# One more block through ScalarE and GpSimd: POOLED from 6 to 7 in a two-layer graph kernel

## What was changed

Block 6 now goes the first way as well. ScalarE copies its four banks whole, GpSimd adds the halves, and VectorE's two calls of `add_low` for block 6 are gone. Block 7 stays with VectorE. Conditions that name POOLED follow: the first tiles of block 7 wait for `hi_stored` of block 6 in place of `sum_ready`; `residuals(6)` waits for `added` at 28; the first `store_x1T` waits for `added` at 28 in place of 24; GpSimd's loop of additions runs to tile 27.

```diff
-POOLED = 6
+POOLED = 7
...
             residuals(0)
             asked = spreads(0)
-            add_low(Q - 2, range(0, C - 1))
             normalised(0, asked, range(0, 2))
-            add_low(Q - 2, range(C - 1, C))
             normalised(0, asked, range(2, C))
             residuals(1)
```

## What the kernel has to compute

```python
hidden = x @ W0 + b                        # layer 0
x1 = layernorm(x + (adj != 0) @ hidden / deg[:, None])   # deg: column sums of adj != 0
mx = x1 @ W1                               # layer 1, hyperbolic
XW = tanh(|mx| / |x1| * artanh(|x1|)) * mx / |mx|
gamma = 2 / (1 - sum(XW * XW))
two_mean = (adj @ (gamma * XW)) / (adj @ (gamma - 1))
...                                        # Moebius scaling by adj's row sums, relu between log and exp maps
out = layernorm(x1 + ...)
```

## Baseline

| What | Value |
|---|---|
| Median of 3 runs | 556.41 us (555.87 to 556.49) |
| The profiled execution's own time | 556.35 us |
| Its span, first to last instruction | 554.5 us |
| TensorE busy | 542.0 us |
| VectorE busy | 352.3 us |
| ScalarE busy | 361.8 us |
| GpSimd busy | 120.4 us |
| Granted TensorE clock, mean | 0.994 |

### Profiler output for the unedited kernel

The page is one execution under the profiler, slowest core; times in us unless marked ns, Lnnn a source line. Parts: engine busy times, 40 slices in busy tenths (PEclk is TensorE's granted clock), DMA queues, the critical chain, the costliest instruction groups (busy, mean ns, idle before and its releaser), DMA issues.

```text
span 554.5 us, 9434 instructions
## 1 busy us (share of the span) xinstructions
PE 542.0 (98%) x3406; PEld 493.2 (89%) x3406; DVE 352.3 (64%) x1422; ACT 361.8 (65%) x431; POOL 120.4 (22%) x135
## 2 busy tenths in 40 slices
PE   9999999999999999999999999999999999999992
PEld 7888888888888888888889999999999999999992
DVE  2898987776877766699788850056204565238756
ACT  3655657565656555677787684586646858668885
POOL 3840202020202010122397630031002021022112
PEclk9999999999999999999999999999999999999997
DMA  7979998779999988500015678768877787877681
GB/s 303 403 265 383 403 363 339 297 297 381 375 383 380 356 319 284 203 1 1 1 29 190 239 245 295 295 229 310 296 263 273 269 288 258 313 269 269 242 331 38
DMA packets 22719, 148.07 MB, mean 267 GB/s; under 512 B 2448, under 2 KB 2960, under 8 KB 6288
## 3 DMA queue, kind: packets, MB, share of 16 engines
q1 hardware_dynamic: 22240, 146.68, 70.7%
q10 hardware_dynamic: 432, 0.79, 0.4%
HBM read 143.26 MB, written 4.19 MB: 266 GB/s over the span
## 4 chain that ended last, share of the span: by engine, by line
PE 94%; DVE 2%; POOL 2%; DMA 1%; issue 1%; ACT 0%; SPq 0%; POOLq 0%; DVEq 0%
PE banks L496 42%; PE banks L521 16%; PE banks L523 16%; PE banks L579 5%; PE banks L542 5%; PE banks L543 5%; PE banks L478 4%; DMA wide<-in_x_cols_dram 1%; PE banks L569 1%; POOL feats L244 1%; POOL triple_roots L230 1%; POOL mx_norm L230 0%; DVE nodes L961 0%; POOL rstd L230 0%; POOLq L55 0%
## 5 line engine op out<-in xcount | busy, mean ns | idle before, releaser
L496 PE MATMUL banks<-feats,ring 128*128 128x512 f32 x1024 | 241.4, 393 | 0.0
L496 PEld LDWEIGHTS banks<-feats,ring 128*128 128x128 f32 x1024 | 191.2, 188 | 38.7
L656 DVE TENSOR_SCALAR_CACHE_REDUCE marks<-raw 128x512 uint8<-128x512 f32 x256 | 160.3, 682 | 43.0 <-DMA raw<-in_adj_cols_dram 26.6
L521 PE MATMUL banks<-feats,ring 128*128 128x260 f32 x768 | 182.7, 284 | 0.3 <-DVE feats L790 0.3
L523 PE MATMUL banks<-feats,ring 128*128 128x256 f32 x768 | 182.0, 279 | 0.0
L316 ACT ACTIVATE ring<-marks 128x2048 fp32r<-128x2048 uint8 x64 | 122.6, 1916 | 79.5 <-PE banks L496 79.5
L316 ACT ACTIVATE ring<-raw 128x2048 fp32r<-128x2048 f32 x64 | 121.3, 1909 | 58.9 <-PE banks L523 52.3
L523 PEld LDWEIGHTS banks<-feats,ring 128*128 128x128 f32 x768 | 145.8, 190 | 0.1
L521 PEld LDWEIGHTS banks<-feats,ring 128*128 128x128 f32 x768 | 144.2, 188 | 0.6 <-issue 0.5
L850 DVE SCALAR_TENSOR_TENSOR x1T_sb<-wide 128x256 f32<-128x256 f32 x29 | 12.2, 422 | 76.4 <-ACT wide L372 76.0
L542 PE MATMUL banks<-feats,ring 128*128 128x260 f32 x224 | 53.1, 283 | 0.0
(11 more groups left out here) (173 smaller groups left out, 454.4 us busy)
## 6 DMA issues: line engine op xcount, KB each, us to landing
raw<-in_adj_cols_dram SPq DMA_DIRECT2D x112, 1024.0 KB, 5.5
raw<-in_adj_tail_dram SPq DMA_DIRECT2D x16, 1024.0 KB, 6.0
wide<-in_x_dram SPq DMA_DIRECT2D x4, 1024.0 KB, 8.4
wide<-in_x_cols_dram SPq DMA_DIRECT2D x7, 512.0 KB, 13.3
out_dram<-nodes SPq DMA_DIRECT2D x7, 512.0 KB, 9.6
wide<-in_x_cols_dram SPq DMA_DIRECT2D x2, 256.0 KB, 3.6
out_dram<-nodes ACTq DMA_DIRECT2D x1, 384.0 KB, 2.3
w_sb<-in_w_dram ACTq DMA_DIRECT2D x1, 256.0 KB, 3.6
```

What stands on the lines that cost most here:

```text
L496: last = pe.matmul(acc[:, i, :].rearrange("p (s f) -> p s f", s=2), ring[:, n % RING, c, i * P:(i + 1) * P], both[:, :, C * q + c, :], sta ...
L521: pe.matmul(acc[:, i, 0:G], columns, low[:, t, 0:G], start=(t == 0), stop=False)
L656: last = dve.tensor_scalar(marks[:, n % BYTES, c, :], raw[:, n % RAW, c, :], 0.0, None, ALU.not_equal, ALU.add, accum_out=deg_parts[:, C * ...
```

## Forecast, written ahead of the run

TensorE was taken to bound the kernel, busy for 542.0 of 554.5 us. The 556.35 us before plus 3.6 us of stall behind GpSimd's late root gave 559.95, say 560.0 us, in a range of 558.8 to 562.0.

## Timing with the edit

The kernel now needs 0.84% more time.

| | before | changed |
|---|---|---|
| Median, 4 runs each | 556.45 us (555.87 to 556.71) | 561.0 us (560.29 to 561.59) |
| Ratio to before, 95% interval | | 1.0084 (1.0072 to 1.0096) |
| Profiled execution, its span | 556.35, 554.5 us | 561.59, 559.8 us |

The change made the kernel 4.55 us slower, where 3.6 was forecast. Five more runs of the changed kernel on another occasion gave 561.32 us beside 556.5 of before (ratio 1.0086, 1.0071 to 1.0101).

What follows compares the result with a forecast made beforehand.

Steps and rivals of the forecast that it cites:

- the stall alone: TensorE waiting at layer 1's first transposes for the late root: 3.6 us, giving 559.3 to 560.5 us; chance 0.69.
- a fallen clock: Rival: TensorE's clock falls in the stall before the transposes; 6 us at half rate cost 3 us, 563.0; 1 in 10.
- list of signs: Expected in the profile after: root wait over 8 us, transposes' wait some 3.7 us, granted clock 1.00 around 241.
- VectorE's four additions gain nothing: Before layer 1's first normalisations: without the additions VectorE could start at 233.1, giving TensorE nothing beyond 0.2 us.
- ScalarE's long copies cost nothing: Block 6's copies of 512 columns add 0.9 us of ScalarE work, hidden before the first `store_x1T`, even without later transposes.
- The change of partner between the blocks costs nothing: Tile 0 of block 7 waits for ScalarE's copy of tile 24, over before TensorE gets there: cost 0.
- The additions ahead of the root: GpSimd's root stands behind tile 27's addition and ends at 239.96; the transposes' weight load comes 3.67 us later.
- 0.2 us for the restart: At the first transposes, a stopped array gives back some 0.2 us at restart, estimated between nothing and 0.4 us.
- Nothing is given back later: After the transposes TensorE has almost no idle time for the stall to fill, so nothing is counted back.
- One side reckoning: VectorE's next residuals come 0.73 + 0.05 us behind the transposes' weight load, 0.1 us earlier relative to it than before.
- The likeliest case: The whole kernel at 556.35 + 3.6 = 559.95, say 560.0 us, 0.65% slower, by the stall before the transposes.

Runs made afterwards that it cites:

- the first experiment: The changed kernel with GpSimd's first root moved ahead of its additions of tiles 24 to 27: 556.83 us, ratio 1.0006 to before.
- the filled stall: The changed kernel with extra unused matmuls between tile 0 of chunk 56 and the first transposes: 560.4 us with 14, 560.5 us with 10.

## Looking back

### Why the prediction was right, and where it was not

The time of 561.0 us lies in the range of 558.8 to 562.0, and the sign and the stall behind it were forecast. But it lies outside the 559.3 to 560.5 that the stall alone was given: it is in the range only by the room left towards a fallen clock, and because that fall cost far less than the 3.0 us it was priced at. This much is luck. The prediction's own list of signs also says that it is wrong if the clock falls at this place, and it fell. By its steps:

- **VectorE's four additions gain nothing**: right. The kernel with the root ahead of them and the one with the later table load are within 0.1% of before. The 1.0 us of waits that it compares this with the earlier trace rows is not the whole list: at the start of the kernel the matmuls also wait 1.2 us for VectorE, and the weight loads the same 1.2 and then 0.5 us for a DMA. All of it lies before the first product, so the step stands.
- **ScalarE's long copies cost nothing**: right for the changed kernel, whose first `store_x1T` had 2.4 us of idle time ahead of it. The claim that they would be hidden without the stall as well was too generous: in the first experiment they left 0.51 us of wait on the weight loads.
- **The change of partner between the blocks costs nothing**: right. TensorE works without a gap up to 237.27.
- **The additions ahead of the root**: right, and close. Counted from the first copy, the last addition ended 3.57 us after it (forecast 238.32 - 234.73 = 3.59), and the transposes' weight load came 3.63 us later than before (forecast 3.67). The array's wait was 3.39 us, against 3.67 - 0.24 = 3.43. The sum's 0.2 us for the restart is what the filled stall showed.
- **Nothing is given back later**: right within the noise of a profile. The matmuls behind the first dense product are 246.94 - 234.65 against 241.82 - 234.73, 5.20 us later, and the end is 5.3 later. One side reckoning was off without effect: the residuals came 0.51 us behind the transposes' weight load (241.17 - 240.66), not 0.78, since of the 1.38 us of four normalisations only the last two still run then.
- **The clock**: wrong, and this is the step that failed: the sum held the clock at full speed and put its cost at nothing. It was a rival at 1 in 10, and it is what happened, in all profiled executions with a stall of 2.1 us or more (five of them, the changed kernel twice). The likeliest case, 560.0 us, described the kernel whose stall is filled. The argument was a comparison with the end of the kernel: the clock held there for over 4.3 us without work, so it would survive a shorter stall. But in the changed kernel it also held for 4.7 us after TensorE stopped (237.27 to 241.94), and fell while work was going on. How long the clock stays up after the last work says nothing on whether an idle stretch will lower it. By the Trainium skill, "TensorE: Matmul & The Clock Gate", Part 1, TensorE's activity is watched in a free-running window. A fall that comes some time after the gap fits this, and the stretches above show one, with work under way when the clock went down.
- **The size of that rival** was 3.0 us, from a low stretch of 6 us. It lasted 3.4 us and took 1.6, as the profiles have it, and some 0.8 in the mean of the times. The 6 us were the stretch that the end of the kernel cuts off, with no work after it, and gave no measure for one in the middle.

With these terms the profile closes: 3.39 (stall) + 0.2 (restart) + 1.6 (clock) = 5.2 us, against 561.59 - 556.35 = 5.24. The medians don't close as well. The filled kernels are 3.9 us over before, 0.3 more than stall and restart. This is inside the interval of their ratios (with 14 matmuls, 3.1 to 4.6 us over before); if it is real, what makes it up was not found.

### What to carry to other kernels

Work that is moved to a lightly used engine takes a place in that engine's list. Look at what stands behind the place and who waits for it, not at the engine's share of busy time: GpSimd was busy for 22% of the span and still became the bound. If an engine that sets the time is to stand still in the middle of a kernel, price the stall and the clock behind it: here 3.4 us of stall brought up to 1.6 us more. Where one engine is busy nearly throughout, as TensorE here, taking work off another pays only where the busy one waits for it: 1.0 us in all here, behind the start of the kernel.

### What the runs showed of the hardware

**The clock.** An idle 2.13 us of TensorE was enough to lower it, and an idle 1.2 us, behind 10 matmuls, was not. The fall came 2.75 us (two more additions) to 4.7 us (changed kernel) after TensorE's last work, in three of the four kernels while it worked again. The low stretch lasted 3.4 us in four of the five profiled executions, with stalls of 2.13 to 3.39 us, and 6.8 us in the fifth, with a stall of 4.76.

**VectorE and GpSimd at the same time.** In the kernel with the root between the additions, a normalisation of 128x256 on VectorE took 0.80 us beside a GpSimd addition, where the usual one takes 0.41 (the row gives count, then minimum, median and maximum in ns):

```profile
L709 DVE TENSOR_SCALAR nodes<-nodes,moments,roots x32: 398/407/809, 238.6 to 311.1; 128x256 f32<-128x256 f32 x32
```

And GpSimd's addition took 1.34 us beside VectorE's residuals in the first experiment, 0.74 in the changed kernel. No run changes the overlap alone, so that one engine holds up the other is read from the two being at work at once. In the changed kernel VectorE stood still while GpSimd added, so neither shows there. The Trainium skill, "GPSIMD Engine Reference", section 1, Specifications, has GpSimd's way into SBUF shared with VectorE, with contention where VectorE's instruction has two SBUF inputs or is in a mode that uses two ports. The residuals read two tensors, `nodes` and `wide`, so the second case agrees, with 1.34 us in place of 0.74. The normalisations read one, and whether they use both ports no run here shows.
